# Two batches of context loaded ahead of the tokens, and the tokens' work moved behind more of the context's

**Profiler page.** How to read it: one execution, slowest core, us unless ns; L and a number is a source line. 1 busy time by engine, 2 the same in 40 slices (tenths; PEclk the granted TensorE clock), 3 DMA queues, 4 the chain that set the end, 5 groups by cost and what they waited for, 6 DMA issues and landing times.

```text
span 608.9 us, 9618 instructions
## 1 busy us (share of the span) xinstructions
PE 589.6 (97%) x3755; PEld 403.6 (66%) x3755; DVE 322.1 (53%) x786; ACT 220.1 (36%) x513; POOL 77.2 (13%) x76
## 2 busy tenths in 40 slices
PE   9899999999999989999999889998999999999997
PEld 7656344545456758999999658766655555555587
DVE  1995766587875755222222769884552223131454
ACT  3444566566673364122222375683200010001000
POOL 0052100114005302222221000002001000000000
PEclk9899999999999998999999899999999999999999
DMA  8920000002001653999996100700833832320000
GB/s 185 291 116 1 17 2 1 5 34 55 2 1 27 202 206 98 334 328 341 340 346 229 42 2 1 242 2 20 278 103 90 309 104 87 95 78 0 1 27 28
DMA packets 25691, 71.03 MB, mean 117 GB/s; under 512 B 5270, under 2 KB 13062, under 8 KB 21814
## 3 DMA queue, kind: packets, MB, share of 16 engines
q1 hardware_dynamic: 21910, 58.15, 29.3%
q0 software_dynamic: 3744, 12.38, 6.2%
HBM read 65.02 MB, written 5.49 MB: 116 GB/s over the span
## 4 chain that ended last, share of the span: by engine, by line
PE 84%; DVE 7%; ACT 5%; DMA 2%; issue 1%; SPq 1%; DVEq 0%; POOL 0%
PE bank L2114 21%; PE bank L1594 11%; PE bank L1920 8%; PE bank L1933 8%; PE bank L1747 7%; PE bank L2150 7%; PE bank L1721 5%; PE bank L1765 3%; DMA region<-in_ctxT 2%; PE bank L1690 2%; ACT region L1486 2%; PE bank L1753 2%; ACT region L1492 1%; DVE nmax L1035 1%; PE bank L1575 1%; DVE stage L1046 1%
## 5 line engine op out<-in xcount | busy, mean ns | idle before, releaser
L2114 PE MATMUL bank<-region,kvT 128*128 128x400 f32 x372 | 126.3, 500 | 0.0
L2114 PEld LDWEIGHTS bank<-region,kvT 128*128 128x128 f32 x372 | 70.2, 190 | 52.5
L733 DVE TENSOR_REDUCE nmax<-bank 100x2 f32<-100x722 f32 x64 | 55.2, 905 | 24.9 <-PE bank L1721 24.6
L1159 DVE TENSOR_TENSOR region<-xT,stage 128x800 f32<-128x800 f32 x30 | 29.6, 991 | 71.4 <-PE bank L2114 71.3
L1920 PEld LDWEIGHTS bank<-stage,region 128*128 128x128 f32 x448 | 52.1, 192 | 1.4 <-issue 0.8
L1920 PE MATMUL bank<-stage,region 128*128 128x128 f32 x448 | 52.4, 275 | 0.5 <-ACT stage L1421 0.5
L1933 PE MATMUL bank<-region,stage 128*128 128x256 f32 x224 | 50.9, 380 | 0.0
L1933 PEld LDWEIGHTS bank<-region,stage 128*128 128x128 f32 x224 | 41.5, 190 | 5.2
L2150 PE MATMUL bank<-region,kvt 128*128 128x200 f32 (+1 forms) x192 | 44.5, 389 | 0.3 <-DVE region L1187 0.3
L1444 ACT ACTIVATE stage<-bank,stage 128x128 f32<-128x128 f32 x56 | 16.0, 368 | 67.8 <-PE bank L1920 51.6
L2150 PEld LDWEIGHTS bank<-region,kvt 128*128 128x128 f32 x192 | 33.5, 190 | 9.3 <-DVE region L1187 0.6
(11 more groups left out here) (345 smaller groups left out, 933.0 us busy)
## 6 DMA issues: line engine op xcount, KB each, us to landing
region<-in_e_w SPq DMA_DIRECT2D x28, 1024.0 KB, 5.7
kvT<-in_p_qkv SPq DMA_DIRECT2D x32, 384.0 KB, 3.1
stage<-w_dram POOLq DMA_DIRECT2D x2, 1600.0 KB, 13.4
stage<-in_t_f SPq DMA_DIRECT2D x1, 2048.0 KB, 14.7
kvt<-in_p_o SPq DMA_DIRECT2D x1, 2048.0 KB, 8.6
stage<-in_e_b SPq DMA_DIRECT2D x14, 128.0 KB, 7.4
region<-in_ctxT SPq DMA_DIRECT2D x3, 541.5 KB, 15.8
stage<-w_dram POOLq DMA_DIRECT2D x3, 400.0 KB, 4.9
```

The lines of the kernel that those rows point to most:

```text
L733: dve.tensor_reduce(nmax[:, b % 2, at_h:at_h + 9:8], banks[0:N, bank:bank + 2, 0:M], AX.X, ALU.max, negate=True)\
L1159: dve.tensor_tensor(x_w[n % NW], xT[:, :, at_h], w_bc[h][:, None, e, :].to_broadcast([P, 2, HT]), ALU.mult).then_inc(S["xw_done"], 1)
L2114: ins = pe.matmul(psum[3 * h + j][:, 0:HT], p_w[n % NP][:, k, j * HE:(j + 1) * HE], x_w[n % NW][:, k, :], start=e == 0 and k == 0, stop=e ...
```

**Old kernel.**

- median of three runs: 611.06 us
- the profiled execution: 610.73 us, span 608.9 us
- TensorE (PE) busy: 589.6 us, 97%
- VectorE (DVE) busy: 322.1 us, 53%
- ScalarE (ACT) busy: 220.1 us, 36%
- GpSimd (POOL) busy: 77.2 us, 13%
- mean granted clock of TensorE: 0.986
- TensorE waiting for the context's load, up to 80 us: 1.9 us, once

**Computes.**

```python
def _L0_xattn_ref(x, y, Wq, bq, Wk, bk, Wv, bv, W1, b1, W2, b2):
    q = (x @ Wq + bq).reshape(B, N, NUM_HEADS, HEAD_DIM)   # x: layernormed tokens
    k = (y @ Wk + bk).reshape(B, M, NUM_HEADS, HEAD_DIM)   # y: context
    v = (y @ Wv + bv).reshape(B, M, NUM_HEADS, HEAD_DIM)
    scores = jnp.einsum('bnhd,bmhd->bhnm', q, k) * scale
    attn = jax.nn.softmax(scores, axis=-1)
    out = jnp.einsum('bhnm,bmhd->bnhd', attn, v).reshape(B, N, IMAGE_DIM)
    h = jax.nn.relu(out @ W1 + b1)
    return h @ W2 + b2
...
x = x + tanh(g_xattn[0]) * _L0_xattn_ref(_layernorm(x), ctx_768, ...)
x = x + tanh(g_ffn[0]) * _L0_ffn_ref(_layernorm(x), ...)
x = x + tanh(g_xattn[1]) * _L1_xattn_ref(_layernorm(x), ctx_768, ...)   # quantises the context
x = x + tanh(g_ffn[1]) * _L1_ffn_ref(_layernorm(x), ...)
```

**Patch.** The load of context part 2 (batches 2 and 3) is queued ahead of the tokens' load. On TensorE the turn of the tokens moves behind the values of batch 3, the queries behind the keys of batch 4, and the first score wave behind the keys of batch 5; the wait for the evicted queries ahead of batch 4 goes. ScalarE's evictions follow the same order, and its square root for the layernorm now stands behind the evictions of batch 2. VectorE's and GpSimd's programs stay as they are.

```diff
             load_context(1)
+            load_context(2)
             sp.dma_start(x[:, :, :], d["x"].rearrange("b n d -> n b d")).then_inc(S["x_in"], 16)
-            load_context(2)
...
             context_out(1)
+            context_out(2)
             layernorm_scale()
-            context_out(2)
-            context_keys_out(3)
+            context_out(3)
             layernorm_turn()
-            context_values_out(3)
+            context_keys_out(4)
...
             for b in range(4, B):
-                context_out(b)
+                if b > 4:
+                    context_keys_out(b)
+                context_values_out(b)
...
             pe.wait_ge(S["consts_in"], 16)
+            project_values(3)
             turn_tokens()
-            project_values(3)
+            project_keys(4)
             pe.wait_ge(S["w_q_in"], 16)
...
-            pe.wait_ge(S["q_out"], 4)
-            project_context(4)
+            project_values(4)
+            project_keys(5)
             score_wave(0, 0)
-            project_context(5)
+            project_values(5)
             pe.wait_ge(S["f2_abs"], 1)
             pe.wait_ge(S["x_max"], 2)
```

**Effect.** Slower: a run takes 0.82% more time than it did.

| | before | after |
|---|---|---|
| median of 20 runs | 609.47 us | 620.45 us |
| lowest and highest run | 607.2 and 628.0 us | 610.17 and 627.41 us |
| ratio | | 1.0082, interval 1.0049 to 1.0114 |
| the profiled execution, and its span | 610.73 us, 608.9 us | 627.41 us, 625.5 us |
| mean granted clock in it | 0.986 | 0.956 |

The ratio leaves out the longest runs on both sides (609.47 x 1.0082 = 614.5 us); the execution profiled here is one of those left out, its low clock lasts long, and a shorter one is shown with the first experiment.

The account below looks back on a forecast made before the run. TensorE sets the pace at the start, then its second wave waits for VectorE's maxima: 1.5 us later plus 1.8 us of slow clock gives +3.3 us, 614.0 us, range 608.5 to 617.0.

Parts of the forecast that it names:

- The sign: Whole kernel: slower, by 3.3 us; chance of faster by over 1% 0.03, within 1% 0.90, slower by over 1% 0.07.
- the early load removes the hole at batch 2 and its low clock: TensorE at batch 2's keys: 1.91 us hole and 1.80 us of slow clock go, 3.7 us gained.
- the root would end at 22.7 and be 3.5 us late: ScalarE's layernorm square root, now behind batch 2's evictions, ends at 22.7 instead of 19.17.
- The tokens' landing: Tokens queue behind 541 KB of context, so their statistics start near 17.5 instead of 15.34.
- VectorE's maxima of the first score wave would end near 49.3: VectorE, nearly without a gap behind the root, ends the first score maxima near 49.3 instead of 45.79.
- TensorE would run to the second wave and wait about 5 us there for the maxima: TensorE, 3.7 us earlier, is ready for its second wave near 44.6 and waits about 5 us for VectorE's maxima.
- the second wave would start near 49.8, 1.5 us late: TensorE's second score wave starts near 49.8 instead of 48.34, some 1.5 us later.
- the low clock would cost 1.8 us more: TensorE after the hole of about 5 us before the second wave: slow clock costs 1.8 us again.
- the later landing of the tokens: Rival in the experiments: tokens loaded behind batches 2 and 3 cost the time; load order alone would give about 1.008; no chance given.

Follow-up runs that it names:

- the first experiment: The changed kernel run once more, unedited, for a second trace: 610.31 to 626.8 us in four runs, ratio 1.0038 to the kernel before; its profiled execution took 610.31 us.

**Why the prediction was right, and where a step of it failed.**

The prediction was 614.0 us, 3.3 us slower, in a range of 608.5 to 617.0. The ratio to the kernel before the change, 1.0082 (1.0049 to 1.0114), puts it at 614.5 us. The sign came out. The size was 5.0 us (3.0 to 6.9), not 3.3, and the time met 614.0 so closely because the sum started from some 610.7 us, where the median of 20 runs before the change is 609.47. Over all 20 runs on each side the medians are 609.47 and 620.45 us, 11.0 us apart, and 620.45 lies outside the range. Where TensorE waits and what the low clock costs did not come out as told.

**The main cause.** The kernel is slower because TensorE now waits 4.70 us for the spread queries and then works on at half clock, for a time that differs between executions. With batches 2 and 3 loaded early, TensorE reaches the first score wave at 40.15 us instead of 42.21, although batch 5's keys now stand ahead of it. That wave needs the queries spread by GpSimd; the spread stands behind an all-reduce, that behind VectorE's sums, and those behind the layernorm's square root, which ScalarE now does after batch 2's evictions, 3.67 us later. The spread ends at 44.80 instead of 41.13, and TensorE, which had no hole there before, idles for 4.70 us. Behind the hole the granted clock falls to half. With the hole filled by idle matmuls, the wave no earlier and all else as changed, the clock stays full and the kernel takes 611.83 us (610.96 to 614.26, ratio 1.0039), where the changed kernel's 20 runs lie between 610.17 and 627.41 around 620.45. In those 20 runs the time goes with the mean granted clock: 0.956 to 0.972 in the 14 above 618 us, 0.978 to 0.986 in the 6 below 617. With the root moved 2.04 us earlier the hole shrinks from 4.70 to 2.31 us. With both, the second wave starts 0.5 us earlier than before the change, and the kernel stands at 1.0024 (1.0003 to 1.0045).

- **That the early load removes the hole at batch 2 and its low clock, 3.7 us: held.** The window from 15 to 20 us has TensorE busy for 5.00 of 5.00 us at clock 1.00, and batch 2's keys take 2.59 us instead of 4.39. The prediction called this hole the only one, and it was not: the change also took away a wait of 0.69 us for the evicted queries ahead of batch 4, which the sum put at nothing. With batch 5's keys counted, TensorE is some 4.6 us ahead at the first score wave.
- **That the root would end at 22.7 and be 3.5 us late: held.** It ended at 22.84 and 22.51 in the two traces of the changed kernel, against 19.17. That its place delays VectorE's chain is shown by moving it alone: 2.04 us at the root were 2.04 at the all-reduce and 2.02 at the first wave. The tokens' landing, forecast near 17.5, was 16.6 and did not bind.
- **That VectorE's maxima of the first score wave would end near 49.3: held,** 49.45 and 49.11 us.
- **That TensorE would run to the second wave and wait about 5 us there for the maxima: failed.** The hole opened one wave sooner, 4.70 us before the first wave, and GpSimd ended it. Before the change the spread was done at 41.13 and TensorE came at 42.21, so no wait showed in the rows, only 1.1 us of room. That room was the thing to look for: TensorE came 2.1 us earlier and the spread ended 3.7 us later.
- **That the second wave would start near 49.8, 1.5 us late: right only without the low clock.** It was 49.83 with the hole filled, 0.43 us behind the end of the maxima (49.40), so VectorE's chain does set it as told; in the changed kernel 50.08 in one execution and 51.94 in another.
- **That the low clock would cost 1.8 us more: mis-sized.** It is no fixed price. Where the clock was back before 50 us, half speed hid in part in the wait for the maxima and cost 0.54 us (5.57 us from the first wave's start to the second's, against 5.03 with the hole filled). Where it stayed low past 70 us, batch 1's first wave started 12.1 us later than in that execution (76.01 against 63.93). A fixed 1.8 between such ends came near the ratio partly by luck.

One rival, the later landing of the tokens, does not stand as the cause: with the tokens loaded first again and only the engines' order changed, the hole was 4.71 us and the ratio 1.0077 (1.0041 to 1.0112). The early load is not innocent either: alone, in the engines' old order, it brought TensorE 2.35 us early to a spread that ended 1.30 us late, a hole of 2.63 us and a ratio of 1.0085 (1.0051 to 1.0119), of which its trace shows 1.97 us at the second wave. Each half of the change is enough to open the hole.

Open: with root and hole both repaired the first 62 us are 0.5 us shorter than before the change and the kernel some 1.5 us longer. In one trace of each it loses 1.70 us at one place, 421 to 425 us, where its clock falls behind waits that the kernel before the change has too, at full clock; whether that is the rule is not shown. Why the low clock lasts longer in one execution than in another was not tried.

On the clock, the Trainium skill's page "TensorE: Matmul & The Clock Gate", section "Part 1: The HAM clock gate (the "warmup" mystery)", says that TensorE has two levels, 1.2 and 2.4 GHz, that the lower is the default, and that activity lifts it. The traces agree on the levels: 0.50 and 1.00, and score waves of 1.54 and 0.87 us. That activity lifts the clock shows only late in one execution of the changed kernel, where TensorE was busy for 5.00 of 5.00 us at 0.50 in each window from 45 to 70 us before it rose.

On GpSimd, the Trainium skill's page "GPSIMD Engine Reference", section "2.1 Instruction dispatch", says that the first call to a freshly loaded kernel pays about 6 us of loading that no instruction in a profile shows. The gap here is like it in size: the spread starts 7.05 to 7.69 us after the all-reduce starts, in the eight traces, and the profile puts 6.59 to 7.25 us of it down to no releaser. Whether code is loaded there no run here shows.

**What to carry to other kernels.**

Before an engine is made to arrive earlier, look up for each thing that it will need next when that was ready, also where the trace shows no wait: 1.1 us of room before the first score wave was all that lay between TensorE's gain and a hole. When evictions are reordered, follow the small operation that a whole chain of another engine hangs on (one square root of 0.21 us here), and keep it ahead of the bulk. On TensorE a hole is priced with the low clock behind it, and that price varies between executions, so the single runs have to be looked at as well as their median.

**What was not expected of the hardware.**

The clock can stay at half while TensorE is busy without a gap: 5.00 of 5.00 us busy at 0.50 in each window from 45 to 70 us, on the same products of context that ran at 1.00 before the hole and, in another execution of the same kernel, were back at 1.00 after 50 us. A hole of 2.31 us was enough to bring that on. What a wait does to the clock also differs between executions: a wait of 1.5 us that ends between 418.8 and 433.9 us, alike in all eight traces, was followed by a lower clock in six of them (a mean of 0.51 to 0.76 in the window of 5 us in which the projections behind it start) and by 1.00 in two. And GpSimd, after an all-reduce of 0.45 us, took up its next operation only 7 us after that all-reduce had begun, though in one trace of the changed kernel the queries that it reads had been ready for 5.6 us when it started.
